# First tile of a sequence-mixer and feed-forward kernel: x in two halves, its rms spread by TensorE, the weights split in other places

### What does this kernel compute?

```python
xn = rmsnorm(x)                             # x * rsqrt(mean(x*x) + eps)
z, xbc, dt_raw = split(xn @ w_in)           # 512, 768 and 8 columns
xc = silu(conv(xbc, conv_w) + conv_b)       # 4 taps along the sequence
dt = softplus(dt_raw + dt_bias); a = dt * -exp(a_log)
y = chunked_scan(xc, dt, a) + d_skip * xh   # decays: exp of sums of a
h = x + (rmsnorm(y * silu(z)) * norm_w) @ w_out
m = square(relu(rmsnorm(h) @ w_fc)) @ w_proj
x1 = layernorm(x + h + m)
# second sublayer: a five-matrix feed-forward net on x1, residual, layer norm
```

### What was edited?

The first tile's x is loaded in two halves. Its 1/rms is put on a diagonal by VectorE and spread by one matmul with ones, instead of through DRAM. w_in is loaded and split in two parts, the convolution's and dt's columns ahead of z's, with both lo parts on GpSimd; w_fc and w_proj are first copied to a DRAM tensor and loaded from there into hT and m. The other three weights are split inside the first tile (hi on ScalarE, lo on GpSimd). dt and the sums come ahead of most taps, ScalarE makes the first tile's operands of the exponents, and the first piece of chk is loaded ahead of the second tile's rms. The core of the diff:

```diff
+        mlp_raw = nc.dram_tensor("mlp_raw", (2, P, KD * HID), F32, kind="Internal").ap()
-                  (E[:].rearrange("p b h n -> p (b h n)"), w_fc_hi, w_fc_lo, w_fc),
-                  (chk_xh[:, 0:KH * D], w_pj_hi, w_pj_lo, w_proj)]
+                  (hT[:].rearrange("p b k n -> p (b k n)").bitcast(F32), w_fc_hi, w_fc_lo, w_fc),
+                  (m[:].rearrange("p b j n -> p (b j n)")[:, 0:KH * D].bitcast(F32), w_pj_hi, w_pj_lo, w_proj)]
@@ SyncE @@
-                load_x(0, 0)
+                for n, sm_ in enumerate((s_xh0, s_x)):
+                    part = rows(x, 0)[:, 2 * n:2 * n + 2, :]
+                    sp.dma_start(x_in[:, 2 * n:2 * n + 2, :], part).then_inc(sm_, 16)
+                sp.dma_start(w_in_st[:, :, XBC], w_in_rows[:, :, XBC]).then_inc(s_stage[0], 16)
                 load_xT(0, 0)
...
+                sp.dma_start(w_in_st[:, :, Z], w_in_rows[:, :, Z]).then_inc(s_wz, 16)
...
+                for n in (2, 3):
+                    src = staged[n][3]
+                    part = mlp_raw[n - 2].rearrange("p (k n) -> p k n", n=src.shape[1])
+                    sp.dma_start(part, src.rearrange("(k p) n -> p k n", p=P)).then_inc(s_mraw, 16)
+                sp.wait_ge(s_mraw, 32)
+                for n in (2, 3):
+                    sp.dma_start(staged[n][0], mlp_raw[n - 2]).then_inc(s_stage[n], 16)
+                load_half(0, 0)
                 load_residual(0, 0)
                 load_x(1, TILE * D)
                 load_xT(1, TILE)
+                copy_piece(0)
                 spread_rstd(1)
-                sp.wait_ge(s_wlo, len(staged))
-                load_half(0, 0)
-                copy_piece(0)
@@ TensorE, head @@
+                pe.wait_ge(s_diag, CH)
+                pe.matmul(pj_banks[0][:], ones[:], y[:].rearrange("p b n -> p (b n)")[:, 0:TILE], start=True,
+                          stop=True).then_inc(s_rs0, 1)
                 pe.wait_ge(s_wdt, 2)
+                pe.wait_ge(s_xnl0, 1)
                 dt_rows(w, 0)
+                pe.wait_ge(s_wlx, 1)
+                for m in CONV_ORDER[:3]:
+                    xbc(w, 0, m)
+                sums(0)
+                for m in CONV_ORDER[3:]:
+                    xbc(w, 0, m)
                 pe.wait_ge(s_wlo, 1)
-                for m in CONV_ORDER:
-                    xbc(w, 0, m)
                 for c in range(CH):
                     z_rows(w, c)
-                sums(0)
-                pe.wait_ge(s_wlo, len(staged))
                 iteration(w_first, 0, False, True)
@@ ScalarE, head @@
+                for h_ in range(HEADS):
+                    ins = nc.scalar.activation(to_l[:, h_, :], cum_l[:].bitcast(F32), ACT.Copy,
+                                               scale=own_head[:, h_:h_ + 1])
+                ins.then_inc(s_dop, 1)
                 for c in range(CH):
-                    z_silu(w, 0, c)
...
+                    ins = nc.scalar.activation(from_s[:, c, :], cum_s[:].bitcast(F32), ACT.Copy,
+                                               scale=own_chunk[:, c:c + 1])
+                ins.then_inc(s_dop, 1)
@@ ScalarE, first tile: after decays(w, i, 0), (w, i, 1), (w, i, 2) @@
+                    if not mlp:
+                        split_hi(1)
...
@@ GpSimd, head @@
-                for n in range(1, len(staged)):
...
+                nc.gpsimd.tensor_tensor(w_in_lo[:, :, XBC], w_in_st[:, :, XBC], w_in_hi[:, :, XBC].bitcast(F32),
+                                        ALU.subtract).then_inc(s_wlx, 1)
+                pool.wait_ge(s_whi, 1)
+                nc.gpsimd.tensor_tensor(w_in_lo[:, :, Z], w_in_st[:, :, Z], w_in_hi[:, :, Z].bitcast(F32),
+                                        ALU.subtract).then_inc(s_wlo, 1)
@@ GpSimd, first tile: after make_ud(w, i, 1), (w, i, 2), (w, i, 3) @@
+                    if not mlp:
+                        split_lo(1)
...
@@ VectorE, head @@
+                dve.wait_ge(s_rsx, 1)
+                for c in range(CH):
+                    nc.vector.tensor_scalar(y[:].rearrange("p b n -> p (b n)")[:, c * P:(c + 1) * P], ident[:],
+                                            rsx[:, c:c + 1], None, ALU.mult).then_inc(s_diag, 1)
...
+                for k, done in enumerate((s_xn0, s_xn)):
+                    nc.vector.tensor_tensor(xT[:, k, :], xT[:, k, :], pj_banks[0][:], ALU.mult).then_inc(done, 1)
+                for k, (ready, done) in enumerate(((s_xnh0, s_xnl0), (s_xnh, s_xnl))):
+                    dve.wait_ge(ready, 1)
+                    nc.vector.tensor_tensor(xnT_lo[:, k, :], xT[:, k, :], xnT_hi[:, k, :].bitcast(F32),
+                                            ALU.subtract).then_inc(done, 1)
...
+                dt_and_a(step, 0)
+                for m in CONV_ORDER[:2]:
+                    for n in range(TAPS - 1):
+                        tap(step, w, 0, m, n)
+                sums_lo(0)
...
+                for m in CONV_ORDER[2:]:
+                    for n in range(TAPS - 1):
+                        tap(step, w, 0, m, n)
                 halo(0)
```

More of the change, by code:

```diff
@@ L215, in post_ln_block @@
         s_masks = sem("masks_ready")
+        s_mraw = sem("mlp_weights_copied")
+        s_xh0 = sem("x_half_loaded")
+        s_diag = sem("x_rstd_diagonal_ready")
+        s_rs0 = sem("x_rstd_spread_by_pe")
+        s_xn0 = sem("xn_half_ready")
+        s_xnh0 = sem("xn_half_hi_ready")
+        s_xnl0 = sem("xn_half_lo_ready")
+        s_wz = sem("w_z_staged")
+        s_whx, s_wlx = sem("w_xbc_hi_ready"), sem("w_xbc_lo_ready")
         s_stage = [sem(f"{n}_staged") for n in ("w_in", "w_out", "w_fc", "w_proj")]
@@ L272, in post_ln_block @@
         h = A("h", [P, CH, D])
-        hT_hi, hT_lo = A("hT_hi", [P, KD, TILE], F32R), A("hT_lo", [P, KD, TILE], F32R)
+        hT = A("hT", [P, 2, KD, TILE], F32R)
+        hT_hi, hT_lo = hT[:, 0], hT[:, 1]
         MB = 3
         m_fc = A("m_fc", [P, 2, TILE])
-        m_hi, m_lo = A("m_hi", [P, MB, TILE], F32R), A("m_lo", [P, MB, TILE], F32R)
+        m = A("m", [P, 2, MB, TILE], F32R)
+        m_hi, m_lo = m[:, 0], m[:, 1]
         x1 = A("x1", [P, CH, D])
@@ L286, in post_ln_block @@
                   (x1[:].rearrange("p c n -> p (c n)"), w_out_hi, w_out_lo, w_out),
-                  (E[:].rearrange("p b h n -> p (b h n)"), w_fc_hi, w_fc_lo, w_fc),
-                  (chk_xh[:, 0:KH * D], w_pj_hi, w_pj_lo, w_proj)]
+                  (hT[:].rearrange("p b k n -> p (b k n)").bitcast(F32), w_fc_hi, w_fc_lo, w_fc),
+                  (m[:].rearrange("p b j n -> p (b j n)")[:, 0:KH * D].bitcast(F32), w_pj_hi, w_pj_lo, w_proj)]
+        w_in_st = staged[0][0].rearrange("p (k n) -> p k n", k=KD)
+        XBC, Z = slice(INNER, PROJ), slice(0, INNER)
         flat3 = lambda ap: ap[:].rearrange("p k n -> p (k n)")
@@ L375, in spread_rstd @@
                     sp.dma_start(row.rearrange("(p c) -> p c", c=CH), rsx).then_inc(s_rsd, 16)
-                    sp.wait_ge(s_rsd, 16 * t + 16)
+                    sp.wait_ge(s_rsd, 16 * t)
                     ge(sp, s_xn, t)
@@ L395, in _ @@
                 sp.sem_inc(s_x1o, 1)
-                load_x(0, 0)
-                load_xT(0, 0)
[L398 to L407, removed]
+                for n, sm_ in enumerate((s_xh0, s_x)):
+                    part = rows(x, 0)[:, 2 * n:2 * n + 2, :]
+                    sp.dma_start(x_in[:, 2 * n:2 * n + 2, :], part).then_inc(sm_, 16)
@@ new lines, in _ @@
+                w_in_rows = w_in.rearrange("(k p) n -> p k n", p=P)
+                sp.dma_start(w_in_st[:, :, XBC], w_in_rows[:, :, XBC]).then_inc(s_stage[0], 16)
+                load_xT(0, 0)
+                for dst, src in ((a_log_b, a_log.partition_broadcast(P)),
+                                 (dt_bias_b, dt_bias.partition_broadcast(P)),
+                                 (dskip_b, d_skip.partition_broadcast(P)),
+                                 (norm_w_sb, norm_w), (conv_w_sb, conv_w), (conv_b_sb, conv_b)):
+                    sp.dma_start(dst[:], src).then_inc(s_params, 16)
@@ new lines, in _ @@
+                sp.dma_start(w_in_st[:, :, Z], w_in_rows[:, :, Z]).then_inc(s_wz, 16)
+                dst, hi, lo, src = staged[1]
+                sp.dma_start(dst.rearrange("p (k n) -> p k n", n=D), src.rearrange("(k p) n -> p k n", p=P)).then_inc(s_stage[1], 16)
+                for n in (2, 3):
+                    src = staged[n][3]
+                    part = mlp_raw[n - 2].rearrange("p (k n) -> p k n", n=src.shape[1])
+                    sp.dma_start(part, src.rearrange("(k p) n -> p k n", p=P)).then_inc(s_mraw, 16)
@@ L648, in iteration @@
                     state(w, i, 1)
+                    if not mlp:
+                        pe.wait_ge(s_wlo, 2)
                     out_rows(w, i, 0)
@@ L692, in iteration @@
                         z_rows(w, 3)
+                    if not mlp:
+                        pe.wait_ge(s_wlo, 3)
                     fc(w, 0, w)
@@ L704, in _ @@
                 w = w_head
+                pe.wait_ge(s_diag, CH)
```

(121 more changed lines are left out.)

### What does the profiler show before the change?

One profiled execution on the slowest core, in us unless ns is written; L12 is line 12 of the kernel. 1 busy time (PEld: TensorE's weight loads), 2 busy tenths in 40 slices (PEclk: granted clock), 3 DMA queues, 4 the chain that ended last, 5 costly groups with the idle time before them and its releaser, 6 DMA issues.

```text
span 1300.7 us, 19143 instructions
## 1 busy us (share of the span) xinstructions
PE 1208.8 (93%) x6450; PEld 1013.7 (78%) x6450; DVE 794.3 (61%) x1385; ACT 644.7 (50%) x1231; POOL 257.9 (20%) x221
## 2 busy tenths in 40 slices
PE   3559999999999999998699999999999999999996
PEld 2347787888888888876588888888888888888885
DVE  2759788898989898974433633536335363353633
ACT  3627888788878787865321413224133241332410
POOL 0621625353534434351000000000000000000000
PEclk9769999999999999999799999999999999999998
DMA  6021312131212213122520000100001000010000
GB/s 211 1 75 61 86 61 86 57 96 37 90 67 87 75 59 102 38 84 87 235 120 1 17 17 1 32 0 13 19 0 32 0 9 23 0 32 0 8 9 18
DMA packets 30440, 66.54 MB, mean 51 GB/s; under 512 B 4032, under 2 KB 22080, under 8 KB 28736
## 3 DMA queue, kind: packets, MB, share of 16 engines
q1 hardware_dynamic: 30400, 66.01, 15.1%
HBM read 57.59 MB, written 19.94 MB: 60 GB/s over the span
## 4 chain that ended last, share of the span: by engine, by line
issue 51%; POOL 0%; DVE 0%; POOLq 0%; DVEq 0%
POOL rsv_b L1695 0%; DVE o_sb L1771 0%; POOLq L1693 0%; DVEq L1529 0%; POOLq L359 0%
## 5 line engine op out<-in xcount | busy, mean ns | idle before, releaser
L1681 ACT ACTIVATE full<-bank,scale 128x512 f32<-128x512 f32 x128 | 88.3, 690 | 383.9 <-PE bank L1584 383.9
L1584 PE MATMUL bank<-hB_lo,h_sb 128*128 128x512 f32 x512 | 200.2, 391 | 0.0
L1584 PE MATMUL bank<-hB_hi,h_sb 128*128 128x512 f32 x512 | 199.7, 390 | 0.0
L1584 PE MATMUL bank<-hA_hi,h_sb 128*128 128x512 f32 x512 | 199.2, 389 | 0.0
L1584 PE MATMUL bank<-hA_lo,h_sb 128*128 128x512 f32 x512 | 199.2, 389 | 0.0
L1746 DVE CAST hA_hi<-full 128x512 fp32r<-128x512 f32 x64 | 27.3, 427 | 185.9 <-ACT full L1681 185.9
L1695 POOL TENSOR_TENSOR rsv_b<-mv_b,eps 128x4 f32<-128x4 f32 x8 | 10.7, 1341 | 655.2 <-DVE mv_b L186 655.2
L1162 DVE SCALAR_TENSOR_TENSOR xc<-xp,conv_w_sb,xc 128x512 f32<-128x512 f32 x144 | 113.9, 828 | 5.2 <-ACT xc L762 5.1
L1584 PEld LDWEIGHTS bank<-hA_lo,h_sb 128*128 128x128 f32 x512 | 96.1, 188 | 20.0
L1584 PEld LDWEIGHTS bank<-hA_hi,h_sb 128*128 128x128 f32 x512 | 96.1, 188 | 20.1
L1584 PEld LDWEIGHTS bank<-hB_hi,h_sb 128*128 128x128 f32 x512 | 96.2, 188 | 19.2
(11 more groups left out here) (205 smaller groups left out, 3024.3 us busy)
## 6 DMA issues: line engine op xcount, KB each, us to landing
chk_xh<-w_ffn SPq DMA_DIRECT2D x16, 704.0 KB, 4.3
ffn_raw<-w_ffn SPq DMA_DIRECT2D x8, 1408.0 KB, 7.9
h_sb<-ffn_raw SPq DMA_DIRECT2D x2, 4096.0 KB, 17.6
x_in<-x SPq DMA_DIRECT2D x8, 512.0 KB, 4.7
xT<-x_t SPq DMA_DIRECT2D x8, 512.0 KB, 4.6
x_res<-x SPq DMA_DIRECT2D x8, 512.0 KB, 3.9
x_rows<-x SPq DMA_DIRECT2D x8, 512.0 KB, 3.4
x_in<-x_rows SPq DMA_DIRECT2D x8, 512.0 KB, 4.4
```

The costliest lines, as they stand in the source:

```text
L1584: ins = pe.matmul(o, a_, b_, start=first and n == 0, stop=last and n == 1, skip_group_check=True)
L1681: nc.scalar.activation(full[:, n % FULL, :], b[:], ACT.Gelu, scale=scale[:, 1 + n // KH, n % KH:n % KH + 1]).then_inc(s_gd, 1)
```

### What were the times without the change?

| what | value |
|---|---|
| median of three runs | 1303.56 us |
| the profiled execution: its own time, its span | 1302.72 us, 1300.7 us |
| busy share of the span: TensorE, VectorE, ScalarE, GpSimd | 93%, 61%, 50%, 20% |
| TensorE busy in 20 to 30, 30 to 40, 40 to 50, 50 to 60 us | 8.77, 8.05, 3.97, 3.80 us |
| TensorE busy in 60 to 75, 75 to 100, 100 to 150 us | 5.13, 19.37, 47.05 us |
| granted clock in 40 to 50, 50 to 60, 60 to 75, 75 to 100, 100 to 150 us | 1.00, 0.51, 0.61, 0.68, 1.00 |

### What happened to the run time?

The kernel now needs 1.5% less time.

The changed kernel takes 1282.68 us (median of four runs, 1278.32 to 1284.47), against 1301.85 us for the kernel before beside it; the ratio is 0.9851, with a 95% interval of 0.9817 to 0.9885. That is some 19 us less. The profiled execution took 1283.02 us with a span of 1280.9 us; before, the span was 1300.7 us.

What follows compares the result with a forecast made beforehand. The prediction took the first tile, where TensorE mostly waits for other engines, as the place of the gain: about 35 us saved, 8 and 5 us given back, net 22: 1303.6 - 22 = 1282 us, range 1268 to 1295.

Steps and rivals of the forecast that it cites:

- the give-back: Inside the first tile: about 8 us lost by VectorE beside GpSimd's splits, plus perhaps 5 us for ScalarE's work and second rms.
- three waits of the first tile: Before the steady pace: waits at the start, at the taps and inside the tile go, together about 35 us.
- The wait for chk: Inside the first tile: the 13.1 us wait goes, as the load is issued before the second tile's rms is known.
- The exponents' operands: Inside the first tile: the exponents no longer wait 3.0 us for operands from GpSimd.
- The start: Before the first matmul: faster rms spread and w_in split on GpSimd put it near 13 us, 8 us earlier.
- The taps: Ahead of the first tile: nine taps without GpSimd's splits beside them take 6.1 us instead of 16.84, 10.7 us less.
- The 5 us: ScalarE's copies, the operands it now makes and the later spread of the second rms may cost another 5 us.
- The size of 8 us: First tile: during 12.3 us of GpSimd splits, VectorE at 0.68/1.87 of its pace loses 64% of that time.
- The rival: DRAM-copied weights hold the queue, chk stays late, splits and ScalarE's copies cost more: about 1304 us; within 0.5% given 0.10.

### Why was the prediction right, and where its terms were off?

The forecast was 1282 us, faster; measured were 1282.68. Its mechanism is what the traces and runs show, but that the number agrees within 1 us is luck: the gain was forecast 8 us too large and the give-back 4 us too large, so the net was 18 us at the second tile and 19 at the end instead of 22, and the forecast counted from 1303.6 us where the median beside the result was 1301.85.

The main cause of the gain of 19 us is that three waits of the first tile are gone, and the largest is the wait for the first piece of chk. In the old order the load stood in the queue behind the second tile's rms, which ScalarE computes only inside the first tile, and VectorE waited 13.1 us for it. With only that load and the copy of its piece put back behind the rms in the changed kernel, VectorE waited 14.5 us and the kernel lost 13.1 us of its gain. The shares of the other two, the start and the taps, are read from the traces; no run takes either of them alone out of the change.

Point by point:

- The wait for chk, forecast at 13.1 us: the stretch around it became 12.9 us shorter. Right.
- The exponents' operands, forecast at 3.0 us: 3.4 us, because ScalarE makes them in the head. Right.
- The start, forecast at 8 us with the first matmul near 13 us: it started at 17.57, a gain of 3.7. The step that failed is that splitting w_in on GpSimd would take the split out of VectorE's way. The spread of the rms was slower than assumed, 3.9 us from the rms to the scaling of xT instead of about 2, but that scaling still began 4.7 us earlier than before; then GpSimd's split of w_in, from 10.63 to 16.88 us, held VectorE's two lo parts of xnT for 5.79 us instead of 1.29. When GpSimd was made to wait for them, the first matmul started at 13.01 us, where the forecast had it, and the first tile 3.7 us earlier.
- The taps, forecast at 10.7 us: VectorE's last tap gained 10.3 us over the first matmul, near the forecast, but 3.1 us of it did not reach TensorE, because ScalarE, busy from 33.3 to 44.2 us but for 0.3 us with z, the operands and the silu, ended last. The forecast had read VectorE alone. In the kernel before, taking the splits away from the taps, with zeros for their lo parts, ended the last tap 10.9 us earlier, yet the first tile only 5.3 us earlier.
- So the gain before the give-back was 27 us instead of the forecast 35.
- What comes back was forecast at 13 us: 8 for VectorE beside the splits and 5 for ScalarE's copies, its new operands and the spread of the second rms. It was 9.2 us after the gain had reached its height at 71 us, and the splits are nearly all of it: with GpSimd's two large splits replaced by fills of nearly the same length, which read nothing and leave the lo parts of two weights out, the second tile began 8.7 us earlier and the kernel took 8.8 us less. The 5 us were an over-estimate: VectorE's scaling of the second xT, at 62.12 us, waited for nothing, and the 3.1 us that ScalarE did cost lie in the head, in the point on the taps.
- The size of 8 us was near, but its reasoning was not. It let VectorE run at 36% of its pace while GpSimd splits, from the mean of nine taps. The rows show no slower pace but a stop: one multiplication took 3.88 us instead of 1.2 and one tap 4.86 instead of 0.74, both until GpSimd's instruction had ended, while instructions with an input from a PSUM bank kept their length beside the splits (0.47 us at 69.63 us, 0.19 at 70.99). The Trainium skill says the same in "SBUF — State Buffer", section "Who interferes with whom": a VectorE instruction with two inputs in SBUF contends with a GpSimd instruction that reads SBUF, not with one that only writes, and the port pair that the two share is an exclusive lock. The trace agrees: beside fills the same multiplication took 1.21 us.
- The rival, a time of about 1304 us through weights that pass through DRAM and hold the queue, did not come about: both copies were in the queue by 10 us, the loads behind them were issued from 18.86 us on, and chk, issued at 19.72, landed 8.2 us later, long before VectorE wanted it at 47 us.

What stays open is the last microsecond or two: how much of the 8.8 us came from GpSimd's later state work, since the fills were 1.7 us shorter than the splits in all, and how far TensorE's fall to 1.2 GHz from 93 to 100 us, which vanished with the splits, counts for itself. The rows bound the latter: the dry stretch and the low clock together cost the 2.1 us that the lead lost at 100 us. In the kernel where GpSimd waits with its split of w_in, TensorE's wait was as long (4.14 us), but the clock was back sooner (0.84 granted from 89 to 94 us, where the changed kernel has 0.53 from 95 to 100), and VectorE then waited 0.68 us instead of 2.03; why the clock came back sooner is not shown.

### What carries over to other kernels?

Look first for the load whose place in the queue makes it wait for a value that it doesn't need: moving it ahead was worth 13 us here, about as much as all the faster work around it (14 us before the give-back). Moving a GpSimd instruction that reads SBUF moves its price with it, so put it where VectorE's work takes an input from PSUM, or where VectorE waits anyway, even if that means that GpSimd waits. And when one engine's chain becomes shorter, sum the next engine's chain beside it before booking the gain.

### What did the runs show of the hardware?

A long GpSimd instruction that reads SBUF stopped even a tiny VectorE instruction: 128x32 elements, with one input, took 1.01 us at 75.12 us beside GpSimd's decay of the state, and 0.18 us elsewhere. In the kernel where GpSimd waits with its split of w_in, 128x8 elements took 1.89 us at 17.00 us and ended with the split of z's columns, against 0.16 us. In the kernel with fills in place of the two large splits, a fill, which only writes, left the two-input instructions their length (a tap 0.74 us, the multiplication 1.21), but one of one input, on 128x704 elements, took 1.54 us beside it instead of 0.52 with GpSimd idle. TensorE, with no matmul from 90 to 93 us, ran at a granted clock of 0.50 and 0.53 in the next 7 us, and its 128x256 products took 0.41 us each instead of 0.28; so a stop of VectorE of 4 us cost some 2 us more behind it. And one load that landed 1.7 us earlier decided whether VectorE's lo parts took 2.44 or 5.79 us, with the same instructions in the same order: GpSimd's split began earlier, and its second part then had to wait 0.75 us for ScalarE, which let VectorE in.
